# First attention: denominators from columns of ones beside the values, gathered by shifted unit matrices

### What is the reference?

```python
qh, kh, vh = (t.reshape(BN, 8, 8, 128) for t in (q, k, val))
scores = einsum('bhdi,bhdj->bhij', qh, kh) / sqrt(8)
scores = where(mask > 0, scores, -1e9)
attn = softmax(scores, axis=-1)
o = einsum('bhij,bhdj->bhdi', attn, vh).reshape(BN, 64, 128)
o = gelu(o)                                  # exact
out = einsum('de,bew->bdw', Wo, o) + bo
x = x + tanh(g_xattn[0]) * (out * masks)     # then the first feed-forward
```

### Which lines change?

The value tile gets 8 columns of ones beside each head's 8 columns of values, in a slot that was zero. One round of matmuls then writes weighted values and sums, to neighbouring rows of the same bank; each batch has a bank of its own (`po` even, `pd` odd) and all its four slots. The matmuls of `denominators(b, e)` are gone. ScalarE copies each batch's bank when it is done. For each pair, two f32 matmuls with `shift` (unit matrices shifted by 8 rows, one up, one down, with the unwanted columns zero) bring each batch's sums to the rows of its own values (the two batches use different rows), into `pd`; one reciprocal of 512 columns reads them there. Division and gelu are done for each batch (8 of each instead of 4), gelu all after the last step. The weights of the output product are laid out to suit, in 16 small transfers instead of 8. Omitted below: declarations, and waits whose counts only follow.

```diff
+        od = regB[:, 4096:6144].rearrange("p (b n) -> p b n", b=4)
         rec = regB[:, 6144:6656]
-        oall = regB[:, 4096:6144].rearrange("p (b n) -> p b n", b=NB // 2)
         tmp = sb("tmp", [P, 3, D])
         pproj, psa, pst = codes.sum[:, 2, :], codes.sum[:, 0:2, :], ps("st", [P, 2, D])
-        pmix, po, pd = ps("mix", [P, D]), ps("o", [P, D]), ps("den", [P, D])
+        pmix, po, pd = ps("mix", [P, D]), ps("o_even", [P, D]), ps("o_odd", [P, D])
         s_xl = [sem(f"x_landed_{i}") for i in range(4)]
...
                     if b in (2, 3):
                         sp.wait_ge(s_wz, 1)
                         u = b - 2
-                        for j in range(4):
-                            sp.dma_start(wo2[32 * j + 16 * u:32 * j + 16 * u + 16, u, :],
-                                         a["l0_wo_t"][16 * j:16 * j + 16, :]).then_inc(s_ol, 16)
+                        for g in range(8):
+                            sp.dma_start(wo2[16 * g + 8 * u:16 * g + 8 * u + 8, u, :],
+                                         a["l0_wo_t"][8 * g:8 * g + 8, :]).then_inc(s_ol, 16)
                     if b == 5:
...
-                for i in range(4):
-                    nc.gpsimd.memset(ones4[:, i, 8 * i:8 * i + 8], 1.0).then_inc(s_c, 1)
+                for u in range(2):
+                    nc.gpsimd.affine_select(out=shift[:, u, :], in_=ones[:], compare_op=ALU.is_equal, fill=0.0,
+                                            base=8 - 16 * (1 - u), pattern=[[-1, P]], channel_multiplier=1)\
+                      .then_inc(s_c, 1)
+                pool.wait_ge(s_c, 5)
+                for u in range(2):
+                    for e in range(2):
+                        at = 16 * e + 8 - 8 * u
+                        nc.gpsimd.memset(v[:, u, :, e:H0:2, at:at + 8], 1.0).then_inc(s_c, 1)
+                    nc.gpsimd.memset(shift[:, u, :].rearrange("p (g i) -> p g i", i=16)[:, :, 8 - 8 * u:16 - 8 * u], 0.0)\
+                      .then_inc(s_c, 1)
 
                 def mask_added(b):
...
                 def weighted_values(b, e):
                     u = b % 2
+                    out = (po, pd)[u]
                     if e == 0:
                         pe.wait_ge(s_v, 2 * b + 2)
-                        if u == 0 and b:
-                            pe.wait_ge(s_od, b // 2 * 2)
+                        if b >= 2:
+                            pe.wait_ge(s_od, b - 1)
+                        if u and b >= 3:
+                            pe.wait_ge(s_rec, b - 1)
                     pe.wait_ge(s_pt, b * 8 + 4 * e + 4)
                     for n in range(WN):
                         c = slice(n * P, (n + 1) * P)
                         for j in range(4):
-                            nc.tensor.matmul(po[32 * j:32 * j + 32, c], v[:, u, n, 2 * j + e, :], pt[:, 2 * j + e, c],
-                                             start=(u == 0 and e == 0 and n == 0), stop=(u == 1 and e == 1),
-                                             skip_group_check=True)
-
-                def denominators(b, e):
-                    u = b % 2
-                    for j in range(4):
-                        mm = nc.tensor.matmul(pd[32 * j:32 * j + 32, :], ones4[:, 2 * u + e, :], pt[:, 2 * j + e, :],
-                                              start=(u == 0 and e == 0), stop=(u == 1 and e == 1),
-                                              skip_group_check=True)
+                            mm = nc.tensor.matmul(out[32 * j:32 * j + 32, c], v[:, u, n, 2 * j + e, :],
+                                                  pt[:, 2 * j + e, c], start=(e == 0 and n == 0), stop=(e == 1),
+                                                  skip_group_check=True)
                     mm.then_inc(s_pv, 1)
+
+                def denominators(pair):
+                    pe.wait_ge(s_od, 2 * pair + 2)
+                    for u in range(2):
+                        mm = nc.tensor.matmul(pd[:, :], shift[:, u, :], od[:, (2 * pair + u) % 4, :], start=(u == 0),
+                                              stop=(u == 1))
+                    mm.then_inc(s_den, 1)
 
                 def step(b):
                     n = b + 1
                     more = n < NB
                     scores_t(b, 0)
+                    if b % 2 == 0 and b:
+                        denominators(b // 2 - 1)
                     if b + 2 < NB:
                         proj(b + 2)
                     if more:
...
                         scores(n, 2)
                     scores_t(b, 3)
-                    denominators(b, 0)
                     if more:
                         scores(n, 3)
                     weighted_values(b, 1)
                     if more:
                         maxima_as_rows(n)
-                    denominators(b, 1)
 
...
                     step(b)
-                pe.wait_ge(s_ol, 16 * 9)
+                denominators(NB // 2 - 1)
+                pe.wait_ge(s_ol, 16 * 17)
                 for b in range(NB):
-                    pe.wait_ge(s_gel, b // 2 + 1)
+                    pe.wait_ge(s_gel, b + 1)
                     if 3 <= b < NB - 2:
                         pe.wait_ge(s_tmp, b - 2)
-                    nc.tensor.matmul(out_of(b), wo2[:, b % 2, :], oall[:, b // 2, :], start=True, stop=True)\
+                    nc.tensor.matmul(out_of(b), wo2[:, b % 2, :], h_n[:, b, :], start=True, stop=True)\
                       .then_inc(s_y, 1)
...
                 def stored(b):
                     act.wait_ge(s_pv, 2 * b + 2)
-                    if b > 1:
-                        act.wait_ge(s_o, b // 2)
-                    nc.scalar.copy(od[:, 0, :], po[:, :]).then_inc(s_od, 1)
-                    nc.scalar.copy(od[:, 1, :], pd[:, :]).then_inc(s_od, 1)
-
-                def gelu(pair):
-                    act.wait_ge(s_o, pair + 1)
-                    nc.scalar.activation(oall[:, pair, :], oall[:, pair, :], ACT.Gelu).then_inc(s_gel, 1)
+                    if b >= 4:
+                        act.wait_ge(s_o, b - 3)
+                    nc.scalar.copy(od[:, b % 4, :], (po, pd)[b % 2][:, :]).then_inc(s_od, 1)
+
+                def gelu(b):
+                    act.wait_ge(s_o, b + 1)
+                    nc.scalar.activation(h_n[:, b, :], h_n[:, b, :], ACT.Gelu).then_inc(s_gel, 1)
 
                 for b in range(NB):
                     exponentials(b, 0)
                     if b + 2 < NB:
                         biased(b + 2)
-                    if b % 2 == 0 and b:
-                        stored(b - 1)
                     for m in range(1, 4):
                         exponentials(b, m)
-                for pair in range(NB // 2 - 1):
-                    gelu(pair)
-                stored(NB - 1)
-                gelu(NB // 2 - 1)
+                    stored(b)
+                for b in range(NB):
+                    gelu(b)
 
             @block.vector
             def _(dve):
...
-                        at = 16 * s + 8 * e
+                        at = 16 * e + 8 * s
                         nc.vector.tensor_tensor(v[:, s, :, e:H0:2, at:at + 8],
...
-                def reciprocal(pair, half):
-                    dve.wait_ge(s_od, 2 * pair + 2)
-                    c = slice(256 * half, 256 * half + 256)
-                    nc.vector.reciprocal(rec[:, c], od[:, 1, c]).then_inc(s_rec, 1)
-
-                def divided(pair):
-                    dve.wait_ge(s_rec, 2 * pair + 2)
-                    nc.vector.tensor_tensor(oall[:, pair, :], od[:, 0, :], rec[:, :], ALU.mult).then_inc(s_o, 1)
+                def reciprocal(pair):
+                    dve.wait_ge(s_den, pair + 1)
+                    nc.vector.reciprocal(rec[:, :], pd[:, :]).then_inc(s_rec, 2)
+
+                def divided(b):
+                    dve.wait_ge(s_rec, b // 2 * 2 + 2)
+                    dve.wait_ge(s_proj, b + 1)
+                    nc.vector.tensor_tensor(h_n[:, b, :], od[:, b % 4, :], rec[:, :], ALU.mult).then_inc(s_o, 1)
...
+                    if b == 3 or b == 5:
+                        divided(b - 3)
+                        divided(b - 2)
                     if b == NB - 2:
-                        reciprocal(b // 2 - 1, 1)
-                    if b >= 2 and b % 2 and b < NB - 1 or b == NB - 2:
-                        divided(b // 2 - 1)
+                        divided(b - 2)
+                        divided(b - 1)
 
                 def gated(b):
                     if b == 0:
                         dve.wait_ge(s_mg, NB)
-                        dve.wait_ge(s_ol, 16 * 9)
...
                     gated(b)
-                for half in range(2):
-                    reciprocal(NB // 2 - 1, half)
-                divided(NB // 2 - 1)
+                reciprocal(NB // 2 - 1)
+                divided(NB - 2)
+                divided(NB - 1)
                 for b in range(3, NB):
```

(32 more changed lines are left out.)

### What does the profiler show before the change?

The page is one execution under the profiler, slowest core; times in us unless marked ns, Lnnn a source line. Parts: engine busy times, 40 slices in busy tenths (PEclk is TensorE's granted clock), DMA queues, the critical chain, the costliest instruction groups (busy, mean ns, idle before and its releaser), DMA issues. The chain is left out here.

```text
span 1467.2 us, 23312 instructions
## 1 busy us (share of the span) xinstructions
PE 1310.5 (89%) x8745; PEld 704.7 (48%) x8745; DVE 974.1 (66%) x1431; ACT 346.5 (24%) x814; POOL 86.6 (6%) x155
## 2 busy tenths in 40 slices
PE   7998599999999868988999999999687799986875
PEld 3654233333344454456665566655343654532543
DVE  6559988898512373225678777877655268878996
ACT  2433332323330221012021211111101233331221
POOL 4141200000000000000000000000013000000000
PEclk9878799999999989999999999999988799988999
DMA  5344245333020280000010000000310111100000
GB/s 149 100 145 97 68 105 125 93 100 87 0 93 0 42 166 9 0 13 18 14 31 23 24 18 24 25 28 24 102 22 0 42 24 34 33 1 0 14 21 22
DMA packets 70665, 71.12 MB, mean 48 GB/s; under 512 B 43328, under 2 KB 51776, under 8 KB 69952
## 3 DMA queue, kind: packets, MB, share of 16 engines
q1 hardware_dynamic: 69584, 68.76, 18.5%
q10 hardware_dynamic: 1008, 1.35, 0.3%
HBM read 41.78 MB, written 2.10 MB: 30 GB/s over the span
## 5 line engine op out<-in xcount | busy, mean ns | idle before, releaser
L1896 PEld LDWEIGHTS a_ps_b<-h_all,weights_a 128*128 128x128 f32 x768 | 90.5, 196 | 14.4 <-issue 12.5
L1896 PE MATMUL a_ps_b<-h_all,weights_a 128*128 (+1 forms) x768 | 93.3, 282 | 2.0 <-POOL a_ones L1852 2.0
L1976 PE MATMUL a_ps_y<-weights_a,a_o_t 128*128 128x512 f32 x192 | 89.2, 603 | 2.3 <-DVE a_v L2086 1.4
L1090 PE MATMUL f_gate<-h_all,f_w_t 128*128 128x512 f32 (+1 forms) x176 | 91.1, 628 | 0.0
L1090 PE MATMUL f_up<-h_all,f_w_t 128*128 128x512 f32 (+1 forms) x176 | 89.4, 611 | 0.0
L1144 PE MATMUL cc_sum<-weights_a 128*128 128x512 f32 (+1 forms) x176 | 75.7, 592 | 0.0
L444 DVE TENSOR_SCALAR cc_sides<-weights_a,cc_table 128x3072 f16<-128x3072 f32 x31 | 58.0, 1876 | 11.3 <-PE cc_sum L456 11.2
L907 DVE TENSOR_REDUCE a_neg_max<-cc_sum 128x8 f32<-128x1024 f32 x32 | 39.1, 1223 | 36.2 <-PE cc_sum L693 35.9
L1166 ACT ACTIVATE weights_a<-cc_sum,cc_absmax_scaled 128x64 f32<-128x64 f32 x176 | 37.3, 362 | 83.5 <-PE cc_sum L456 83.5
L444 DVE TENSOR_SCALAR cc_sides<-cc_odd_rows_twice,cc_table 128x3072 f16<-128x3072 f32 x27 | 50.4, 1877 | 8.1 <-PE cc_sum L456 8.0
L2756 ACT ACTIVATE a_p_t<-a_ps_st 128x512 f32<-128x512 f32 x64 | 34.8, 596 | 87.8 <-PE a_ps_st L2627 87.7
(11 more groups left out here) (376 smaller groups left out, 2560.9 us busy)
## 6 DMA issues: line engine op xcount, KB each, us to landing
cc_odd_rows_twice<-cc_odd_chunk SPq DMA_DIRECT2D x10, 768.0 KB, 7.5
weights_a<-f_even_chunk SPq DMA_DIRECT2D x10, 768.0 KB, 7.3
weights_a<-cc_odd_rows_twice SPq DMA_DIRECT2D x64, 64.0 KB, 2.1
cc_odd_chunk<-in_l_w SPq DMA_DIRECT2D x15, 256.0 KB, 3.7
weights_a<-in_l_wgu SPq DMA_DIRECT2D x16, 232.0 KB
f_even_chunk<-in_l_w SPq DMA_DIRECT2D x12, 256.0 KB, 3.0
weights_a<-in_l_wq SPq DMA_DIRECT2D x48, 64.0 KB, 2.4
weights_a<-in_l_wo SPq DMA_DIRECT2D x16, 192.0 KB, 8.8
```

What stands on the lines that cost most here:

```text
L1090: mm = nc.tensor.matmul((pg, pu)[w][0:r, g, :], wt[:, u, w, k, 0:r], h_t[:, k, g * D:(g + 1) * D], start=(k == 0), stop=(k == KT - 1), ski ...
L1896: mm = nc.tensor.matmul(pb[:, u % 2, g * P:(g + 1) * P], wq_of(k, u, g), h_t[:, k, bass.ds(b * P, P)], start=(k == 0), stop=(k == KT - 1))
L1976: mm = nc.tensor.matmul(py[:, :], ot[:, u, g * P:(g + 1) * P], wo[:, t, :], start=(t == 0), stop=(t == OT - 1))
```

### What were the times without the change?

| kernel before | |
|---|---|
| device time, median of 3 runs | 1479.33 us (1466.26 to 1483.85) |
| the profiled execution, time / span | 1468.92 / 1467.2 us |
| mean granted TensorE clock | 0.943 |
| TensorE matmul busy | 1310.5 us (89%) |
| VectorE busy | 974.1 us (66%) |
| ScalarE busy | 346.5 us (24%) |
| GpSimd busy | 86.6 us (6%) |

### What was expected?

TensorE was taken to limit the first attention's steps, VectorE the stretch after them. Removed rounds 13.5 us, minus 7 for shifted products and 1.4 for divisions, gave about 5 us gained: 1474 us from 1479, range 1460 to 1486.

### Did it help?

New time over old: 1.0179, so slower.

The changed kernel takes 1489.92 us (median of 3 runs, 1489.75 to 1495.68) against 1479.33 us before: 1.0179 of it, 95% interval 1.0123 to 1.0234. The ratios here leave out runs of the kernel before at a lower clock, the medians do not, so the two need not agree. The profiled executions differ by 21.0 us (their spans are 1488.2 and 1467.2 us), with a mean granted clock of 0.922 after and 0.943 before.

What follows compares the result with a forecast made beforehand.

Steps and rivals of the forecast that it cites:

- TensorE sets the steps: First attention's steps: TensorE is the limit, busy 15.51 of 16 us between 84 and 100 us, VectorE 7.85.
- So what shortens TensorE's steps up to the last cast of the maxima counts: First attention: TensorE time saved before the last maxima cast counts; saved afterwards it does not, as VectorE limits there.
- 13.5 us from the removed rounds: Steps: of 22.3 us removed from TensorE, second rounds give about 4 us back, first rounds about 9.5.
- 7 us for six shifted products: Ahead of the last cast: six of eight added full f32 matmuls, partly throttled, cost TensorE about 7 us.
- Two divisions on VectorE's last stretch, 1.4 us: Last two pairs: two of four added divisions, 0.69 us each, lie on VectorE's busy stretch and cost 1.4 us.
- find it waiting: ScalarE: the four added gelus come while it is waiting; no time was counted for them in the sum.
- The other side: Shifted products and long reciprocal delay odd batch's values, late gelus delay output products, throttle the rest: 6 us lost, 1485 us.

### Why was the prediction wrong?

The forecast was a gain of 5 us (1474 us, range 1460 to 1486); the kernel lost 10.6 us by the medians, and 21.0 us between the profiled executions. The main cause is TensorE's clock: the granted clock over the seven steps between the first and the last cast of the maxima was 0.63, against 0.81 before, and these steps lost 15.4 of the 21.0 us. The removed rounds of sums had helped to bring the clock back after a fall. In the kernel before it fell four times in this part and stayed down 6 to 11 us each time; in the changed kernel it also fell four times and stayed down 24 to 31 us. Putting dead rounds with zero weights into the changed kernel gave 1462.97 us instead of 1489.92, at a clock of 0.86 in the steps. Removing the rounds from the old kernel, with nothing of the change put in, gave 1492.21 us against 1474.72 beside it, with the steps at 0.50 and 120.9 us instead of 97.0; there the clock fell before the first left-out round, and it did not rise again in the steps.

- **TensorE sets the steps.** Right. The steps stayed TensorE's: busy 105.61 of 112.4 us.
- **"So what shortens TensorE's steps up to the last cast of the maxima counts."** This step failed. It took the clock of the old profile (three steps near full clock, four partly throttled) as fixed, while the clock depends on the work that was taken out. The old profile hinted at it: TensorE was busy 15.51 of 16 us in a stretch at 0.68, so a low clock did not go with idleness there. The second step took 17.4 us at 0.50 instead of 11.5 at full clock; one such step costs more than the whole expected gain. The Trainium skill, "TensorE: Matmul & The Clock Gate", Part 1, says that the default state is throttled and activity releases it, with just two levels. The traces agree as far as the levels go: whole steps stand at 1.00 or at 0.50, that is 2.4 or 1.2 GHz. The same page's section "HAM oscillation" puts the fall down to idle gaps. Here, with the rounds left out of the old kernel, the clock stood at 0.50 for 120.9 us in which TensorE was busy 116.82, and in the kernel before it fell in a stretch of 4 us of which TensorE was busy 3.64; the measurement decides.
- **13.5 us from the removed rounds.** Mis-sized at full clock, about twofold or more. The first step took 11.1 us with rounds and 10.8 without, the second 11.6 and 10.9 (the kernel with the shifted products cut to 8 columns, at clocks of 1.00 and 0.95): 0.3 to 0.7 us a step, against 1.3 us counted (0.5 and 0.8). The scores behind the first round now wait for a maximum (0.64 us in the first step of the changed kernel). Seven such steps give 2 to 5 us. At half clock 2.65 us a step were counted; the first step took 18.5 us with the dead rounds, at a clock a little above 0.50, and 17.5 us in the old kernel without rounds at 0.50. That is a gain of at least 1.0 us, and the traces do not give it more closely.
- **7 us for six shifted products.** Too little at the clock they got. The three pairs ahead of the last cast took 11.2 us, 3.64 to 3.78 each, at 0.50. With the clock up a pair took 2.0 us and lengthened a step by 1.7 us, so there the 7 us were enough. Cutting the products to 8 columns gained nothing (1495.91 us, measured apart from the changed kernel's 1489.92), as the clock then never rose again once it had fallen.
- **Two divisions on VectorE's last stretch, 1.4 us; the gelus "find it waiting".** The stretch from the last cast to the last statistics lost 4.0 us. From the last cast to the end of the decoding's last sides on VectorE it took 17.6 us instead of 17.0, one division. Behind the sides VectorE waited 2.16 us for the first output product and 0.29 us for the next; the rest is mostly the second division. The divisions were priced well, the wait was put at nothing in the sum. The first output product stood on TensorE behind the last pair's products, which took 3.78 us at half clock; the gelus were late too, but the first was done before these products were. With gelus and products moved, in the kernel with dead rounds, the stretch took 32.8 us instead of 34.4, and with the late order at a clock of 0.84 it took 32.6.
- **The other side.** The prediction named the throttle as something that takes "the rest", for 1485 us; it was the first cause.

Even with the clock held up, the forecast gain would not have come. By the figures above the rounds give 2 to 5 us, three pairs take 5.1, and the stretch behind the steps takes 1.5 us more (32.6 us instead of 31.1): an estimated loss of about 2 to 5 us. With one bf16 matmul as filler in the place of each round the steps take 87.8 us, and that kernel measured 1466.87 us beside 1484.26 of the kernel before; as both spread by over 20 us, a gain over the kernel before is likely, not shown. The filler was not tried beside the old sums, so how much of such a gain would be the change's own stays open.

### What carries over to other kernels?

Before taking matmuls out of a stage whose granted clock lies between the two levels, price its steps at either clock: the gain from less work was 0.3 to 0.7 us a step at full clock, the price of the lower level 6.5 (17.4 us instead of 10.9). If the clock stays down, try a cheap filler in the old places: one bf16 matmul in each took 7.3 us where the f32 rounds had taken 22.3, and gave a clock of 0.90 in the profiled execution, though one run of four still took 1488.28 us. And compare kernels by stretches between the same events together with their clock, as the total mixes the change with the clock that the run got.

### What did the runs show of the hardware?

TensorE can be nearly fully busy for 120.9 us (116.82 us by the profile) and stay at 0.50 all that time, mostly in small matmuls on 32 rows or columns; in the kernel before, the clock fell in a stretch of 4 us of which TensorE was busy 3.64. Matmuls with weights of zero bring the clock back as real ones do: 0.86 over the steps with dead rounds, 0.81 with the real ones. The same kernel gets different clocks from run to run: the kernel before took 1456.31 us at a mean clock of 0.953 and 1491.45 at 0.927, while the changed one had 0.915 to 0.923 in each of its three runs. What activity exactly the clock answers to, these runs do not settle.
